# Graph attention and a mixture of experts: tile 1's attention ahead of tile 0's feed-forward, token sums off TensorE

## The chip, the cores and the metric

One core of one Trainium2 chip runs the whole program. The metric is the device time of one execution in microseconds (us).

## The reference

1354 tokens of 256 features pass through one graph attention layer and one feed-forward layer, with a residual each:

```python
h = layernorm(x) @ W
e = leaky_relu(h @ a[:F] + (h @ a[F:]).T, 0.2)
att = softmax(where(adj > 0, e, -1e12));  neg = -softmax(where(adj > 0, -e, -1e12))
x = x + elu(concat([att @ inp, neg @ inp]) @ wtrans)      # inp = layernorm(x)
flat = layernorm(layernorm(x)) * scale + bias
hs, he = swiglu(flat @ shared_in.T), swiglu(flat @ expert_in.T)
x = x + hs @ shared_out.T + b + sum_e comb[:, e] * (he @ expert_out[e].T)   # 2 of 8 experts of one group
```

## The kernel before

The tokens are cut twice. As columns of the scores and as values they are 11 blocks of 128 (`T`); as rows they are 11 tiles of 124 (`R`). Values V = inp @ wtrans (both halves) are made once for all tokens and kept as float16 pairs, a high part and a low part (`v_hi`, `v_lo`); so are all weights. Each product is three matmuls (high·high, high·low, low·high).

Start. DVE and GpSimd (POOL) make the layer norm's statistics in parts (`NORM_PARTS`), ACT and POOL scale the input (L592, L502), PE transposes it (L1138), ACT and DVE split it. With `wa_parts` (W·a) PE makes the scores' summands as columns (`st_cols`, L1146) and as rows (`st_row`, L1155). `token_sums` (L1162) multiplies the float32 input by ones for the mean of all tokens, which goes into column N of `inp_hi`/`inp_lo`: the last value block needs it. ACT copies the row of t out (L611), `columns` (from L835) scales the columns, and t as three bfloat16 rows goes by PE, ACT (L728) and a DMA (L414) into both mask buffers `madj[0]` and `madj[1]`.

A tile's attention has these steps. ACT makes the mask from the adjacency (`mask`, L580, L582); DVE takes the greatest t under the mask with either sign (`prepare_max`, L869, twice) and the shift (`prepare_shift`, L877 to L883); PE transposes it (`mrow_part`), ACT copies it (`mrow_copy`). Then for three units `u` of 4, 4 and 3 blocks: PE adds mask, t and shift (`shifts`, L1207), DVE adds ACT's `ramps` (`scores`, L896), ACT takes the exponential and the high part, POOL the low part (`lows`, L524), and PE multiplies with the values (`attend`). DVE divides and adds (`tail_start`, L904 to L914), ACT's `elu_part` and DVE's `tail_middle` and `tail_end` (L919 to L931, with POOL's L508) end in `y`, the feed-forward's normalised input. The feed-forward of a tile runs among the attention steps of the next: `flat_transposes` (L1232), gate, hidden layers, `swiglu`, `shared_out`, four `expert_pair`s.

Every engine's order is written out by hand. Between start and the repeated `tile(t)` stands a hand-ordered passage: `v_tile(0)` to `v_tile(10)` with tile 0's units between them, and then `tile(1, True)`, in which branches of `first` also place the last weights. Value blocks rotate over PSUM banks by

```python
V_BANK = [0, 4, 6, 7, 4, 6, 7, 4, 6, 7, 4]
if j >= 4: pe.wait_ge(vl_done, j - 2)
```

Weights come through six staging slots; slot n is loaded again when the low part of weight n is done (`low_done`). `BY_POOL` names those that POOL splits in three steps (L515 to L519); for the others ACT makes the high part (L587) and DVE the low part (L780). A `link` is a wait of an engine for its own instruction.

## Time and profile before

| | us |
|---|---|
| median of 3 runs (range) | 364.55 (364.41 to 364.88) |
| the profiled execution's own time | 364.94 |
| its span, first to last instruction | 363.1 |
| PE busy / DVE / ACT / POOL | 334.9 / 283.1 / 202.3 / 154.8 |

The span is 1.84 us shorter than that execution's time; the execution is 0.39 us above the median. Busy times add to the span only with the idle time of the same engine. PE is the matmul engine, PEld its weight loads, DVE VectorE, ACT ScalarE, POOL GpSimd, SP the queue of DMAs.

### The profile page before, as it was taken

What the parts mean: (1) busy time and instruction counts of PE and PEld (TensorE: products, weight loads), DVE (VectorE), ACT (ScalarE), POOL (GpSimd) and SP (SyncE); (2) the same over time, 40 slices, a digit from 0 to 9 for tenths busy, and PEclk for the clock granted to TensorE, in tenths of its full rate; (3) what the DMA queues carried; (4) which work ended last, traced back from release to release, by engine and by line L of the source; (5) the groups of instructions that cost most, each with busy time, mean ns of one, the idle gap of its engine ahead of it and who ended that gap; (6) DMA issues with size and microseconds to landing.
All of it is one profiled execution on the core that took longest, in us unless ns stands there. A gap on an engine that the chain in (4) does not pass through costs nothing.

```text
span 363.1 us, 7731 instructions
## 1 busy us (share of the span) xinstructions
PE 334.9 (92%) x2984; PEld 241.9 (67%) x2984; DVE 283.1 (78%) x734; ACT 202.3 (56%) x385; POOL 154.8 (43%) x143
## 2 busy tenths in 40 slices
PE   0899997299689999999999999999999999999996
PEld 0666564088349759669679579589488487597563
DVE  5836576899988968968978979779779779685564
ACT  2563887395438638538447467377287286361130
POOL 6640587058435416426336236146055055152120
PEclk9998999659999999999999999999999999999999
DMA  7931692802002003002002002002002000000000
GB/s 220 309 113 56 195 208 62 245 2 74 2 1 78 13 0 91 3 12 77 2 15 76 2 14 76 0 18 76 0 16 70 1 16 2 0 19 2 2 14 15
DMA packets 10393, 19.91 MB, mean 55 GB/s; under 512 B 1972, under 2 KB 7332, under 8 KB 10356
## 3 DMA queue, kind: packets, MB, share of 16 engines
q1 hardware_dynamic: 10356, 19.41, 18.9%
q8 instruction: 24, 0.39, 0.5%
q14 instruction: 13, 0.11, 0.1%
HBM read 18.01 MB, written 1.39 MB: 53 GB/s over the span
## 4 chain that ended last, share of the span: by engine, by line
PE 79%; DVE 10%; issue 3%; POOL 3%; ACT 3%; DMA 1%; SPq 0%; DVEq 0%
PE psum L1260 14%; PE psum L1296 10%; PE psum L1300 10%; PE psum L1297 10%; PE psum L1224 6%; PE psum L1219 6%; PE psum L1220 6%; PE psum L1207 3%; PE psum L1190 2%; PE psum L1162 2%; PE psum L1155 2%; DVE work L896 1%; DMA xall<-x 1%; PE psum L1277 1%; PE psum L1281 1%
## 5 line engine op out<-in xcount | busy, mean ns | idle before, releaser
L524 POOL TENSOR_TENSOR work<-work 128x992 f16<-128x992 f32 (+3 forms) x33 | 71.0, 2152 | 39.5 <-ACT work L633 39.5
L1296 PE MATMUL psum<-ew,h_hi 128*128 128x512 f16 x176 | 66.7, 379 | 3.5 <-ACT h_hi L661 2.8
L1297 PE MATMUL psum<-ew,h_hi 128*128 128x512 f16 x176 | 66.7, 379 | 0.0
L1260 PE MATMUL psum<-flat_hi,in_lo 128*128 128x124 f16 (+1 forms) x352 | 60.3, 221 | 0.0
L1260 PE MATMUL psum<-flat_lo,in_hi 128*128 128x124 f16 (+1 forms) x352 | 60.2, 221 | 0.0
L1260 PE MATMUL psum<-flat_hi,in_hi 128*128 128x124 f16 (+1 forms) x352 | 60.2, 221 | 0.0
L1219 PE MATMUL psum<-v_hi,work 128*128 128x257 f16 x242 | 54.9, 273 | 0.0
L1220 PE MATMUL psum<-v_lo,work 128*128 128x256 f16 x242 | 54.8, 273 | 0.0
L533 POOL TENSOR_TENSOR h_lo<-hid,h_hi 128x496 f16<-128x496 f32 (+1 forms) x22 | 30.4, 1380 | 35.0 <-ACT h_hi L661 35.0
L1300 PE MATMUL psum<-ew,h_lo 128*128 128x512 f16 x176 | 45.2, 379 | 0.0
L1012 DVE SCALAR_TENSOR_TENSOR acc_o<-psum,comb,acc_o 128x256 f32<-128x256 f32 x43 | 20.8, 483 | 28.8 <-PE psum L1300 28.5
L628 ACT ACTIVATE work<-work 128x992 f32<-128x992 f32 (+3 forms) x33 | 31.4, 951 | 15.7 <-DVE work L896 15.7
L896 DVE TENSOR_TENSOR work<-psum,ramp 128x496 f32<-128x496 f32 (+3 forms) x66 | 38.0, 617 | 0.6 <-ACT ramp L623 0.5
L648 ACT ACTIVATE flat<-psum,lnsb 128x128 f32<-128x128 f32 x22 | 8.9, 454 | 52.5 <-PE psum L1232 52.5
L1260 PEld LDWEIGHTS psum<-flat_hi,in_hi 128*128 128x128 f16 x352 | 36.0, 102 | 0.2
L623 ACT ACTIVATE ramp<-s_row,t_ramp 128x124 f32<-128x124 f32 (+1 forms) x121 | 36.1, 382 | 0.0
L1260 PEld LDWEIGHTS psum<-flat_lo,in_hi 128*128 128x128 f16 x352 | 35.2, 100 | 0.2
L1260 PEld LDWEIGHTS psum<-flat_hi,in_lo 128*128 128x128 f16 x352 | 35.3, 100 | 0.0
L869 DVE CUSTOM_DVE_ANT_0 ttr_out<-madj,t_row 128x1354 bf16<-128x1354 bf16 x22 | 34.4, 1562 | 0.0
L1224 PE MATMUL psum<-v_hi,work 128*128 128x257 f16 x242 | 32.1, 272 | 1.3 <-POOL work L524 1.3
L633 ACT ACTIVATE work<-work 128x992 f16<-128x992 f32 (+3 forms) x33 | 31.5, 956 | 1.0
L508 POOL TENSOR_TENSOR mv<-mv,neg_half 128x1 f32<-128x1 f32 x11 | 6.1, 553 | 59.5 <-DVE mv L925 59.5
(185 smaller groups left out, 687.4 us busy)
## 6 DMA issues: line engine op xcount, KB each, us to landing
adj_sb<-adj SPq DMA_DIRECT2D x11, 592.4 KB
stage<-ex_out SPq DMA_DIRECT2D x8, 512.0 KB, 4.8
out<-acc_o SPq DMA_DIRECT2D x11, 112.0 KB
xall<-x SPq DMA_DIRECT2D x1, 1120.0 KB
xall<-x SPq DMA_DIRECT2D x2, 512.0 KB, 5.2
stage<-sh_in SPq DMA_DIRECT2D x2, 512.0 KB, 9.7
stage<-ex_in SPq DMA_DIRECT2D x2, 512.0 KB, 10.8
adj_sb<-adj SPq DMA_DIRECT2D x10, 63.5 KB
```

The source lines that it names most:

```text
L524: nc.gpsimd.tensor_tensor(scored(p_lo[:, u], t, u), scored(prob[:, u % 2], t, u), scored(p_hi[:, u], t, u), ALU.subtract).then_inc(plo_don ...
L623: nc.scalar.activation(ramp[:, j, 0:r], s_row[:, i], ACT.Relu, bias=t_ramp[:, j:j + 1], scale=1.0 - SLOPE).then_inc(ramp_ready, 1)
L633: nc.scalar.activation(scored(p_hi[:, u], t, u), scored(prob[:, u % 2], t, u), ACT.Copy).then_inc(phi_done, 1)
L869: prep.link(nc.vector.tensor_tensor_reduce(out=ttr_out[:, :], in0=madj[t % 2][:, 0:N], in1=t_row[:, 0:N], scale=1.0, scalar=-2 * BIG, op0= ...
L896: nc.vector.tensor_tensor(o3, q3, ramp[:, j0:j0 + n, 0:rows(t)], ALU.subtract if s else ALU.add).then_inc(z_done, 1)
L1219: mm(acc_ps[s][:, 0:VW], lhsT=p_hi[:, u, s, i], rhs=v_hi[:, j0 + j, s, 0:VW], start=(j0 + j == 0), stop=False)
L1220: mm(acc_ps[s][:, 0:C], lhsT=p_hi[:, u, s, i], rhs=v_lo[:, j0 + j, s, :], start=False, stop=False)
L1224: ins = mm(acc_ps[s][:, 0:VW], lhsT=p_lo[:, u, s, j * P:(j + 1) * P], rhs=v_hi[:, j0 + j, s, 0:VW], start=False, stop=(j0 + j == T - 1))
L1260: ins = mm(bank[:, c * P:c * P + rows(t)], lhsT=a[:, w, k, cols], rhs=b[:, k, 0:rows(t)], start=(n == 0), stop=(n == len(terms) - 1))
L1296: mm(bank, lhsT=h_hi[:, 1, k, :], rhs=ew[:, 0, k, cols], start=(k == 0), stop=False)
L1297: mm(bank, lhsT=h_hi[:, 1, k, :], rhs=ew[:, 1, k, cols], start=False, stop=False)
L1300: ins = mm(bank, lhsT=h_lo[:, 1, k, :], rhs=ew[:, 0, k, cols], start=False, stop=(k == KH - 1))
```

## The change

- PE: `token_sums` is gone. Its sums are made as `row_sums` over the transposed input, two by ACT (an activation with an accumulator) and two by DVE (`tensor_reduce`); `mean` adds them. `st_cols` takes both parts of `wa` in one matmul of two columns, so a block has 8 matmuls for 12, and `columns` adds the two. 17 matmuls of ones (`keep_busy`, into an unused bank) stand ahead of the first transposes, and 3, 1, 1, 1 and 6 behind the second to sixth.
- V rotates over four banks (5, 4, 6, 7) in place of three; block j waits for low part j-3. `mrow_part(0)` has a bank of its own.
- Tile 1's `mask(1)` stands on ACT ahead of tile 0's first exponential, its maxima on DVE among tile 0's `scores`. Tile 1's attention (units 0, 1, 2) comes ahead of tile 0's feed-forward; a `first_tile` on each engine replaces `tile(1, True)`.
- Weight 4 goes from POOL to ACT and DVE, weight 1's and 4's split stand later; loads go in the order 6, 8, 9, 7, 10 to 13, and adjacency tiles 1 and 2 are loaded earlier. `NORM_PARTS` has four parts, and the pads of the masks are written by POOL in `mask_rows`, once each, between them and behind the scaling.

The repeated `tile(t)` from tile 2 on is unchanged. The diff, cut:

```diff
     BY_ACT_ROWS = 8
     X_PARTS = [(0, 2), (2, 6), (6, T - 1)]
-    NORM_PARTS = [(0, 2), (2, 6), (6, T)]
+    NORM_PARTS = [(0, 2), (2, 4), (4, 6), (6, T)]
     assert C == 256 and KH == 4 and E == 8 and T == 11 and LAST > 64 and 112 < LAST_R <= R
...
-        st_cols_ps = psum[:, 1, 0:2 * T]
-        sums_ps = psum[:, 1, 2 * T:2 * T + 2 * KC].rearrange("p (h k) -> p h k", h=2)
-
-        V_BANK = [0, 4, 6, 7, 4, 6, 7, 4, 6, 7, 4]
+        st_cols_ps = psum[:, 1, 0:4 * T].rearrange("p (t c h) -> p t c h", c=2, h=2)
+
+        V_BANK = [0, 5, 4, 6, 7, 5, 4, 6, 7, 5, 4]
         v_ps = [psum[:, n, :] for n in V_BANK]
         mrow_ps = f_ps[1].bitcast(F16)
+        first_mrow_ps = acc_ps[1].bitcast(F16)
+        fill_ps = f_ps[1]
...
-        BY_POOL = [2, 3, 4, 5, 10, 12]
+        BY_POOL = [2, 3, 5, 10, 12]
         BY_ACT_DVE = [n for n in range(len(weights)) if n not in BY_POOL]
...
-            load_weight(STAGES)
-            load_weight(STAGES + 1)
+            load_adj(1)
+            load_weight(6)
+            load_weight(8)
             sp.wait_ge(t_rows_done, 1)
...
                 sp.dma_start(m[T_PART:SHIFT, :], t_rows[:, :]).then_inc(t_rows_in, 16)
-            load_adj(1)
-            load_weight(STAGES + 2)
             sp.wait_ge(inp_ready, BY_ACT_ROWS)
...
                 sp.dma_start(xall[a:b, T - 1, :], x[(T - 1) * R + a:(T - 1) * R + b, :]).then_inc(x_rows, 16)
-            for n in range(STAGES + 3, len(weights)):
+            load_weight(9)
+            load_adj(2)
+            for n in (7, 10, 11, 12, 13):
                 load_weight(n)
-            load_adj(2)
...
+                nc.gpsimd.memset(m[0:R, N:N + 1], -FAR)
+                nc.gpsimd.memset(m[0:R, N + 1:NP], -BIG).then_inc(mask_pad, 1)
+
             for a, b in NORM_PARTS:
+                if b == T:
+                    mask_rows(madj[0])
                 pool.wait_ge(stats0, b)
...
-                if t == 1:
-                    weight_split(12)
                 rstd(t)
...
             weight_split(2)
-            pool.wait_ge(sums_ready, 1)
+            pool.wait_ge(inp_tr, T)
             pool.wait_ge(wa_ready, 1)
...
             lows(0, 0)
-            weight_split(4)
             lows(0, 1)
...
             weight_split(5)
+            lows(1, 0)
             rstd(0)
-            tile(1)
-            for t in range(2, T - 1):
+            lows(1, 1)
+            flat_low(0)
+            lows(1, 2)
+            weight_split(10)
+            hid_low(0, 0)
+            weight_split(12)
+            hid_low(0, 1)
+            rstd(1)
+            for t in range(2, T):
                 tile(t)
-            tile(T - 1)
             flat_low(T - 1)
...
+            def row_sums(h, k, n):
+
+                after(act, sums_ready, n)
+                nc.scalar.activation(summed[:, :], (inp_hi, inp_lo)[h][:, k, :], ACT.Copy, accum_out=row_sum[:, h, k:k + 1]).then_inc(sums_ready, 1)
+
             act.wait_ge(consts, 1)
...
+            def first_tile():
+                flat_part(0)
+                exps(1, 2)
+                highs(1, 2)
+                weight_hi(8)
+                route_exp(0)
+                tanhs(0, 0)
+                mask(2)
+                hid_high(0, 0)
+                cnt_copy(0)
+                weight_hi(9)
+                tanhs(0, 1)
+                hid_high(0, 1)
+                weight_hi(11)
+                weight_hi(13)
+                ramps(2)
+                mrow_copy(2)
+                elu_part(1)
+
             def tile(t, more):
                 f = t - 1
...
-            weight_hi(1)
+            row_sums(0, 1, 0)
             act.wait_ge(s_mm, 1)
             nc.scalar.activation(s_row[:, 0:512], s_ps, ACT.Copy, scale=1.0 / (X_SCALE * W_SCALE)).then_inc(rows_done, 1)
+            act.wait_ge(inp_l, T)
+            row_sums(1, 0, 1)
             v_high(0)
-            act.wait_ge(t_rows_tr, 1)
-            nc.scalar.activation(t_rows[:, :], t_rows_ps[0:3, 0:NP], ACT.Copy).then_inc(t_rows_done, 1)
             v_high(1)
...
             v_high(2)
+            act.wait_ge(t_rows_tr, 1)
+            nc.scalar.activation(t_rows[:, :], t_rows_ps[0:3, 0:NP], ACT.Copy).then_inc(t_rows_done, 1)
+            ramps(0, 4, 8)
+            v_high(3)
             mrow_copy(0)
-            v_high(3)
-            ramps(0, 4, 8)
             v_high(4)
+            mask(1)
             exps(0, 0)
...
             v_high(6)
-            weight_hi(6)
+            ramps(0, 8, T)
             exps(0, 1)
...
             v_high(7)
-            ramps(0, 8, T)
             v_high(8)
+            exps(0, 2)
+            highs(0, 2)
+            v_high(9)
+            ramps(1, 0, 4)
+            weight_hi(1)
+            weight_hi(4)
+            v_high(10)
+            mrow_copy(1)
+            ramps(1, 4, 8)
+            exps(1, 0)
+            highs(1, 0)
+            ramps(1, 8, T)
+            weight_hi(6)
+            elu_part(0)
+            exps(1, 1)
+            highs(1, 1)
             bias_high()
+            rest_of_s()
             weight_hi(7)
-            exps(0, 2)
-            v_high(9)
-            highs(0, 2)
-            v_high(10)
-            mask(1)
-            ramps(1)
-            mrow_copy(1)
-            elu_part(0)
-            rest_of_s()
-            weight_hi(8)
             act.wait_ge(ln_scaled, 1)
-            tile(1, True)
+            first_tile()
             for t in range(2, T - 1):
...
+
+                nc.vector.tensor_reduce(row_sum[:, h, k:k + 1], (inp_hi, inp_lo)[h][:, k, 0:N], AX_X, ALU.add).then_inc(dve_sums, 1)
+
+            row_sums(0, 0)
+
             def columns():
...
                 dve.wait_ge(st_cols_ready, 1)
-                nc.vector.tensor_scalar(st_col[:, :, :], st_cols_ps.rearrange("p (t s) -> p t s", s=2), 1.0 / (X_SCALE * W_SCALE),
-                                        None, ALU.mult).then_inc(tcols, 1)
+                link(nc.vector.tensor_scalar(st_col[:, :, :], st_cols_ps[:, :, :, 1], 1.0 / (X_SCALE * W_SCALE), None, ALU.mult))
+                nc.vector.scalar_tensor_tensor(out=st_col[:, :, :], in0=st_cols_ps[:, :, :, 0], scalar=1.0 / (X_SCALE * W_SCALE),
+                                               in1=st_col[:, :, :], op0=ALU.mult, op1=ALU.add).then_inc(tcols, 1)
                 dve.wait_ge(tcols, 1)
...
                 nc.vector.tensor_scalar(slope_s[:, :], st_col[:, :, 0], -SLOPE, None, ALU.mult)
-                dve.wait_ge(sums_ready, 1)
-                link(nc.vector.tensor_scalar(row_mean[:, :], sums_ps[:, 0, :], 1.0 / N, None, ALU.mult))
-                nc.vector.scalar_tensor_tensor(out=row_mean[:, :], in0=sums_ps[:, 1, :], scalar=1.0 / N, in1=row_mean[:, :],
-                                               op0=ALU.mult, op1=ALU.add).then_inc(row_mean_done, 1)
...
+            def first_tile():
+                scores(1, 2)
+                weight_lo(7)
+                gate_start(0, logit_ps)
+                gate(0)
+                swiglu(0, 0)
+                gate_end(0)
+                weight_lo(8)
+                swiglu(0, 1)
+                weight_lo(9)
+                prepare_start(2)
+                prepare_max(2, 0)
+                weight_lo(11)
+                prepare_max(2, 1)
+                prepare_shift(2)
+                add_shared(0)
+                tail_start(1)
+                weight_lo(13)
+                add_pair(0, 0)
+                tail_middle(1)
+                add_pair(0, 1)
+                tail_end(1)
+                add_pair(0, 2)
+
             def tile(t, more):
                 f = t - 1
...
+                dve.wait_ge(sums_ready, 2)
+                dve.wait_ge(dve_sums, 2)
+                link(nc.vector.tensor_tensor(row_mean[:, :], row_sum[:, 0, :], row_sum[:, 1, :], ALU.add))
+                nc.vector.tensor_scalar(row_mean[:, :], row_mean[:, :], 1.0 / N, None, ALU.mult).then_inc(row_mean_done, 1)
                 dve.wait_ge(row_mean_done, 1)
                 nc.vector.tensor_copy(inp_hi[:, :, N], row_mean[:, :]).then_inc(row_mean_done, 1)
...
-            weight_lo(1)
-            for j in range(4):
+            for j in range(3):
                 v_low(j)
             scores(0, 0)
-            v_low(4)
-            v_low(5)
+            v_low(3)
+            prepare_start(1)
+            prepare_max(1, 0)
             scores(0, 1)
-            v_low(6)
+            for j in range(4, 8):
+                v_low(j)
+            scores(0, 2)
+            prepare_max(1, 1)
+            prepare_shift(1)
+            row_sums(1, 1)
             mean()
+            v_low(8)
+            v_low(9)
+            weight_lo(1)
+            v_low(10)
+            scores(1, 0)
+            weight_lo(4)
+            tail_start(0)
+            scores(1, 1)
+            tail_middle(0)
+            dve.wait_ge(small_in, 9 * 16)
+            nc.vector.tensor_scalar(lnsb[:, :, :], lnsb[:, :, :], X_SCALE, None, ALU.mult).then_inc(ln_scaled, 1)
+            tail_end(0)
             weight_lo(6)
-            v_low(7)
-            v_low(8)
-            scores(0, 2)
...
+            def keep_busy(n):
+
+                for _ in range(n):
+                    mm(fill_ps, lhsT=fill[:, 0:P], rhs=fill[:, :], start=True, stop=True)
+
+            pe.wait_ge(fill_ready, 1)
+            keep_busy(17)
             pe.wait_ge(consts, 1)
...
-            def token_sums(h, tiles):
-
-                for k in range(KC):
-                    for t in tiles:
-                        ins = mm(sums_ps[:, h, k:k + 1], lhsT=inp[:, t, k * P:(k + 1) * P], rhs=ones_f[:, :], start=(t == tiles[0]), stop=(t == tiles[-1]))
-                return ins
-
             for t in range(TR):
                 inp_transpose(t)
-            token_sums(0, range(TR))
+                keep_busy((0, 3, 1, 1, 1, 6)[t])
             pe.wait_ge(wa_ready, 1)
...
             ins.then_inc(st_cols_ready, 1)
...
+            def first_tile():
+                attend(1, 0)
+                flat_transposes(0)
+                shifts(1, 2)
+                attend(1, 1)
+                pe.wait_ge(rows_done, 3)
+                low_done(pe, 1)
+                low_done(pe, 2)
+                low_done(pe, 3)
+                low_done(pe, 4)
+                gate_logits(0, logit_ps)
+                hidden(0, 0)
+                hidden(0, 1)
+                attend(1, 2)
+                counts(0)
+                low_done(pe, 5)
+                pe.wait_ge(bias_done, 2)
+                shared_out(0)
+                low_done(pe, 9)
+                expert_pair(0, 0)
+                expert_pair(0, 1)
+                mrow_part(2)
+                low_done(pe, 13)
+                low_done(pe, 12)
+                expert_pair(0, 2)
+
...
+            v_tile(2)
             pe.wait_ge(tcols, 3)
...
             ins.then_inc(t_rows_tr, 1)
-            v_tile(1)
-            v_tile(2)
-            mrow_part(0)
             v_tile(3)
             v_tile(4)
+            pe.wait_ge(t_rows_done, 1)
+            mrow_part(0)
+            v_tile(5)
             pe.wait_ge(t_rows_in, 32)
...
             shifts(0, 0)
-            v_tile(5)
             v_tile(6)
...
             pe.wait_ge(pads, 1)
+            pe.wait_ge(vl_done, 4)
             attend(0, 0)
+            shifts(0, 2)
             v_tile(8)
-            shifts(0, 2)
             v_tile(9)
...
             v_tile(T - 1)
+            pe.wait_ge(vl_done, T - 1)
+            mrow_part(1)
+            shifts(1, 0)
             pe.wait_ge(vl_done, T)
+            attend(0, 2)
+            shifts(1, 1)
             st_row(s_rest_ps[:, 0:512], 0, 1, T)
             st_row(s_rest_ps[:, 512:], 0, 2, T).then_inc(s_mm, 1)
-            attend(0, 2)
```

PE, the very start (L1162 sums tokens before; L1187 multiplies ones after; L1138 and L1203 are the same transposes). Before:

```order
L1138 MATMUL psum<-ident_f,work 128x128 x12
L1162 MATMUL psum<-ones_f,work 128x1 x12
L1146 MATMUL psum<-wa_parts,inp_hi 128x1
L1146 MATMUL psum<-wa_parts,inp_lo 128x1
L1146 MATMUL psum<-wa_parts,inp_hi 128x1 x2
```

Now:

```order
L1203 MATMUL psum<-ident_f,work 128x128 x2
L1187 MATMUL psum<-fill 128x512
L1203 MATMUL psum<-ident_f,work 128x128 x2
L1187 MATMUL psum<-fill 128x512 x6
L1211 MATMUL psum<-wa_parts,inp_hi 128x2
L1212 MATMUL psum<-wa_parts,inp_lo 128x1
```

The sums are gone, and matmuls of ones stand between transposes and columns.

DVE, from the first value blocks' low parts on (L1070, now L1121; L896, now L932, are scores; L869, now L905, a maximum; L780, now L810, a weight's low part). Before:

```order
L780 SCALAR_TENSOR_TENSOR in_lo<-stage,in_hi 128x1024
L1070 SCALAR_TENSOR_TENSOR v_lo<-psum,v_hi 128x512 x4
L896 TENSOR_TENSOR work<-psum,ramp 128x4x124 x2
L1070 SCALAR_TENSOR_TENSOR v_lo<-psum,v_hi 128x512 x2
L896 TENSOR_TENSOR work<-psum,ramp 128x4x124 x2
L1070 SCALAR_TENSOR_TENSOR v_lo<-psum,v_hi 128x512
```

Now:

```order
L1121 SCALAR_TENSOR_TENSOR v_lo<-psum,v_hi 128x512 x3
L932 TENSOR_TENSOR work<-psum,ramp 128x4x124 x2
L1121 SCALAR_TENSOR_TENSOR v_lo<-psum,v_hi 128x512
L307 MEMSET carrier 1x1
L905 ISA ttr_out,stat<-madj,t_row 128x1354
L905 ISA stat 128x1
L932 TENSOR_TENSOR work<-psum,ramp 128x4x124 x2
L1121 SCALAR_TENSOR_TENSOR v_lo<-psum,v_hi 128x512 x4
```

Tile 1's first maximum stands between tile 0's first and second scores, and weight 1 has left.

DVE, around tile 0's tail (L904 to L931, now L940 to L967). Before:

```order
L883 TENSOR_SCALAR mcol<-stat 128x2
L904 RECIPROCAL stat<-psum 128x1
L905 RECIPROCAL stat<-psum 128x1
L906 TENSOR_SCALAR tail_sb<-psum,stat 128x256
L907 SCALAR_TENSOR_TENSOR tail_sb<-psum,stat,tail_sb 128x256
```

Now:

```order
L1121 SCALAR_TENSOR_TENSOR v_lo<-psum,v_hi 128x512
L932 TENSOR_TENSOR work<-psum,ramp 128x4x124 x2
L810 SCALAR_TENSOR_TENSOR in_lo<-stage,in_hi 128x1024
L940 RECIPROCAL stat<-psum 128x1
L941 RECIPROCAL stat<-psum 128x1
L942 TENSOR_SCALAR tail_sb<-psum,stat 128x256
L943 SCALAR_TENSOR_TENSOR tail_sb<-psum,stat,tail_sb 128x256
```

Tile 1's first scores and weight 4 stand ahead of the tail, whose start came straight behind tile 1's shift before; tile 1's second scores stand between L950 and L955.

## Rows read from the trace of the kernel before

**Rows 1.** The page, span in 40 equal slices of 9.08 us, busy tenths
```profile
PE   0899997299689999999999999999999999999996
DVE  5836576899988968968978979779779779685564
```

**Rows 2.** Windows: stretch, its us, each engine's busy us (instructions), TensorE clock, DMA share, GB/s
```profile
32.00:60.00 28.00, 25.24 (x147) 13.79 (x146) 18.40 (x40) 20.34 (x36) 17.91 (x11) 0.94 0.59 150
60.00:106.00 46.00, 33.56 (x269) 24.61 (x267) 43.13 (x86) 25.74 (x50) 22.50 (x16) 0.85 0.22 64
```

**Rows 3.** Waits of DVE, 32 to 106 us: waiter, releaser, total us, times, longest
```profile
DVE v_lo L1070 <- ACT v_hi L615: 8.8, 7, 2.5
```

**Rows 4.** Timeline, PE, the start: start us, us, instruction, [idle before <- releaser]
```profile
13.92 5.12 PE L1162 MATMUL psum<-ones_f,work 128*128 128x1 f32 x24
22.99 0.63 PE L1155 MATMUL psum<-inp_hi,wa_parts 128*128 128x512 f16 x1
27.79 2.29 PE L1162 MATMUL psum<-ones_f,work 128*128 128x1 f32 x20
31.74 0.38 PE L1155 MATMUL psum<-inp_hi,wa_parts 128*128 128x512 f16 x1
```

**Rows 5.** Timeline, ACT: normalised input, the row of t, the three rows
```profile
15.33 0.60 ACT L592 ACTIVATE work<-xall,norm 128x256 f32<-128x256 f32 x1 [1.54 <-DVE norm L799]
27.99 1.30 ACT L611 ACTIVATE t_row<-psum 128x1354 f32<-128x1354 f32 x1 [0.75 <-PE psum L1155]
36.92 1.33 ACT L728 ACTIVATE t_rows<-psum 3x1408 bf16<-3x1408 bf16 x1
```

**Rows 6.** Timeline, DVE: tile 0 prepared and scored, then tile 1
```profile
29.46 1.57 DVE L869 CUSTOM_DVE_ANT_0 ttr_out<-madj,t_row 128x1354 bf16<-128x1354 bf16 x1
31.99 0.18 DVE L835 TENSOR_SCALAR st_col<-psum 128x22 f32<-128x22 f32 x1 [0.95 <-PE psum L1146]
35.87 0.17 DVE L883 TENSOR_SCALAR mcol<-stat 128x2 f16<-128x2 f32 x1
47.32 1.24 DVE L896 TENSOR_TENSOR work<-psum,ramp 128x496 f32<-128x496 f32 x2
48.48 0.68 DVE L1070 SCALAR_TENSOR_TENSOR v_lo<-psum,v_hi 128x512 f16<-128x512 f32 x1
49.08 0.31 DVE L1076 CAST inp_hi<-row_mean 128x2 f16<-128x2 f32 x1
59.27 0.77 DVE L1102 TENSOR_SCALAR lnsb<-lnsb 128x4 f32<-128x4 f32 x1
67.50 0.16 DVE L904 RECIPROCAL stat<-psum 128x1 f32<-128x1 f32 x1
71.96 1.25 DVE L896 TENSOR_TENSOR work<-psum,ramp 128x496 f32<-128x496 f32 x2
105.17 0.40 DVE L931 TENSOR_SCALAR tail_sb<-tail_sb,mv 128x256 f32<-128x256 f32 x1
```

**Rows 7.** Timeline, PE: first shifts, and tile 1's feed-forward input
```profile
42.12 0.59 PE L1207 MATMUL psum<-mrow,madj 128*128 128x248 f16 x4
105.63 0.44 PE L1232 MATMUL psum<-ident_f,tail_sb 128*128 128x128 f32 x2 [0.75 <-DVE tail_sb L931]
```

**Rows 8.** Timeline, SP queue: the three rows sent to the masks
```profile
38.28 1.48 SPq L414 DMA_DIRECT2D madj<-t_rows  x2
```

**Rows 9.** By source line, DVE: count, shortest/median/longest ns, first and last start
```profile
L780 DVE SCALAR_TENSOR_TENSOR ew<-stage,ew x6: 1214/1807/3044, 49.5 to 89.6; 128x1024 f16<-128x1024 f32 x6
L950 DVE TENSOR_SCALAR z<-gl,pen x22: 215/225/2094, 76.2 to 350.7; 128x4 f32<-128x4 f32 x22
L959 DVE TENSOR_TENSOR cmp_gt<-cmp_gt,cmp_eq x11: 224/224/2098, 79.2 to 352.4; 128x64 f32<-128x64 f32 x11
L965 DVE TENSOR_SCALAR cnt<-picked x11: 161/162/1191, 85.2 to 352.9; 128x16 f16<-128x16 f32 x11
L881 DVE SCALAR_TENSOR_TENSOR stat<-stat,slope_s,signs x11: 220/220/1093, 35.6 to 306.9; 128x2 f32<-128x2 f32 x11
```

116 lines of the change are left out of this document (35 added, 81 removed).

## The prediction

> **What bounds the kernel now.** I read the page's slices first [rows 1]. PE is at nine tenths from the thirteenth slice (109 us) on and dips only ahead of it: the repeated tiles are bound by PE, and nothing of them is changed. So the question is when that stretch begins. Its first instruction is tile 1's feed-forward transpose at 105.63, which had waited 0.75 us for DVE's L931 [rows 7]; behind it PE never stands idle until the end. Whatever brings L931 forward, PE having done its own by then, comes off the total one for one.
>
> The windows then tell who is the pacemaker ahead of that point [rows 2]. From 60 to 106 us DVE is busy 43.1 of 46.0 us, PE 33.6, ACT 25.7. From 32 to 60 us DVE is busy only 18.4 of 28, and most of its idle time, 8.8 us in seven waits, is for the high parts of value blocks [rows 3]. So DVE idles early and is full late, and tile 1's preparation and scores are in the full part. Ahead of 32 us the timeline shows PE in front: 5.12 us of token sums, then the t row's matmuls at 22.99, 2.29 us of sums again at 27.79 [rows 4].
>
> **Start.** The first sums end at 19.04 (13.92 + 5.12). The input of the seventh block was ready on ACT at 15.93 (15.33 + 0.60) [rows 5]. Without the sums PE goes on from there: 3.1 us gained, and not the whole 4.9 that PE spends on them. Five passes of columns with four matmuls fewer each give some 0.5 more (24 tiny float32 matmuls took 5.12 us, these float16 ones are put at 0.025 each). I take 3.6; the ends are 3.1 and 4.9. The t row's matmuls begin at 19.4, DVE's first maximum at 25.9 instead of 29.46. It takes 1.57 us, so `columns` begins at 27.5 instead of 31.99 [rows 6], since the second sums and a third of the column matmuls no longer stand ahead of it. From there to the shift was 3.9 us (31.99 to 35.87) and stays so: two steps for the mean go, one for adding the columns comes.
>
> The 29 filling matmuls: from 22.99 to 27.79 eighteen matmuls took 4.8 us, 0.27 each; 17 end near 6 us, ahead of the first transposes. At 0.63 each, the length of a single one in rows 4, they would end near 12. Either way the passage waits for the seventh block's input at 15.9, which hides them; so they cost nothing, and would cost their excess if that cover were gone. The finer `NORM_PARTS` and POOL's mask pads end behind the same cover. The second bank for `mrow` and the earlier DMAs cost nothing: the queue had nothing else to do between 26 and 38 us but wait.
>
> PE reaches the s row (31.74 before) at 25.3: 19.4 + 4.8 + 1.1 for 48 column matmuls. Then it needs 1.3 for that row, 3 x 1.3 for three value blocks and 0.7 for the transposes of the three rows, and is at 31.2. ACT has by then two token sums of 1.3 to 1.4 us (the nearest row is the 1.33 us activation of 1408 columns in rows 5), which stand behind the rows and not ahead of them. From L728's start (36.92) to the first shifts (42.12) it was 5.2 us, with the DMAs between (38.28 and 1.48 to issue) [rows 5, 7, 8]. In the trace PE did not wait there, so this is an upper bound; 3.8 (copy, issue, 1 us of landing) is the lower. I take 5.2, for a DMA that PE must now wait for: first shifts at 36.5 instead of 42.12.
>
> **Middle, on DVE, from 36.9.** Durations by rows 6: scores of four blocks 1.2 (47.32 to 48.48), a low part 0.6 (48.48 to 49.08), a maximum 1.6, a weight's low part 1.2 [rows 9]. In the new order: scores 1.2, low 0.6, maximum 1.6, scores 1.2, three lows 1.8, one wait for ACT 1.3 (the mean of rows 3, 8.8 over 7, since ACT now has tile 1's mask in there too), low 0.6, scores of three blocks 0.9, maximum 1.6, shift 0.8, a token sum on DVE 1.6, the mean 0.9, two lows 1.2, weight 1's low 1.2, low 0.6: 17.1, to 54.0. No row shows `tensor_reduce` over 1354 columns. By length the nearest is the maximum (1.57), which I take; at most it is twice that, at least a low part's 0.6. Tile 1's first scores then begin at 54.0, before at 71.96. That is no gain of 18 us: 9 us of DVE's work that stood ahead now stand behind.
>
> **From tile 1's scores to its L931.** Before 33.2 us (71.96 to 105.17). Added: tile 0's tail 4.5 (67.50 to 71.96), low parts of weights 4, 6 and 7, 3 x 1.2, and `lnsb` 0.8 (59.27), together 8.9. So 42.1, and L931 starts at 96.1 instead of 105.17. I round the gain down to 8.9, for a hop or two. It is made of filling DVE's early gaps and of 4.5 us of start, less 3.3 us of work that is new to DVE or has come to it (a token sum, weight 4, the addition in the mean). DVE's other token sum stands ahead of the first maximum, in idle time.
>
> Does another engine hold this back? PE had 25.2 + 33.6 = 58.8 us busy between 32 and 106 [rows 2], partly at the lower clock (0.85 of full on average in the second stretch), and gets 71 (25.3 to 96.1). ACT had 46.1 and gets some 4 more. POOL loses one weight of three steps. Value block j waits for low part j-3, three blocks back as before behind a rotation of four, and is not the last to come. The last weight, 13, waits for weight 7's low part and a DMA, and is needed by the third expert pair, whose 2.6 us lie beside DVE's last 4 us. If DVE is quicker than I say, this is late next.
>
> **Sum.** The profiled execution took 364.94 us (0.39 above the median of the three runs), its span 363.1. 364.94 - 8.9 = **356.0 us**.
>
> **A rule against it.** Some of DVE's full stretch is instructions that took many times their usual length. In rows 9, L950 took 2.09 us for 0.22, L959 2.10 for 0.22, L965 1.19 for 0.16, L881 1.09 for 0.22; the first three at 76 to 86 us in just this passage: 1.9 + 1.9 + 1.0 + 0.9 = 5.7 us. The sum keeps them as they are. The change moves tile 1's shift from behind tile 0's attention to about 48 us, right where by the same sum POOL starts tile 0's last low part and then weight 5. Should its three two-operand steps each lose what L881 lost at its longest (0.87), it is 2.6 us more, 358.6.
>
> [...]
>
> **Rivals.**
> 1. *Collision at tile 1's shift*: as just priced, 358.6; with the token sum at its upper bound (1.6 more) 360.2. For it: both engines are released by the same activation at about 48 us. Against: 1 us of difference and DVE is past. Chance 0.17.
> 2. *Few collisions*: with POOL a weight lighter and the gate at another place, DVE loses none of the 5.7 us: 350.3; half of them, 353.1. Against: POOL's low parts and weight splits still run beside the gate. Chance of below 352.5: 0.20.
> 3. *ACT becomes the pacemaker of the values*: two token sums stand ahead of the first high part and tile 1's mask ahead of the first exponential. Each further wait of rows 3's longest (2.5) comes off. With only the start's 4.5 us left, 360.4. Against: ACT is busy 50 of 71 us. Chance 0.10.
> 4. *The collisions multiply (slower)*: DVE now takes eight weights' low parts while POOL works; L780 took 3.04 at its longest against 1.21. Eight times 1.8, both shifts three times 0.87, the gate's 4.8: 24.4 us for 5.7 now. The kernel becomes slower once more than 5.7 + 8.9 = 14.6 us are lost in this passage; at two thirds of the worst, 16.3, it is 366.6. Against: the median of L780 is 1.81, half way only. Chance 0.05, and 0.01 for anything else that makes it slower.
>
> **Numbers.** My own case, 352.5 to 358.5, has 0.44; the others as given; the last 0.03 are for no change: the gains are given back wait by wait. A measurement can tell about 0.2% (0.7 us) from no change. Faster 0.91, same 0.03, slower 0.06. The range reaches down to all collisions gone and a DMA at its lower bound, 349.5, and up over rivals 1 and 3 to 361.0.
>
> **What would show it.** In the new profile: the first maximum near 25.9, `columns` near 27.5, first shifts near 36.5, tile 1's first scores near 54, L931 (now L967) near 96 with PE's transpose right behind it, and PE without idle time after. DVE's idle time between 32 and 60 down from 9.6 us to some 3. If PE waits at that transpose for something else, or the t row begins later than 21, or DVE's time from tile 1's scores to L967 is over 45 us, the step in question is wrong. An unbroken start but tile 1's scores later than 58 speaks for rivals 1 or 3.

## The result, and the profile after

| | before | after |
|---|---|---|
| median of 11 runs each (range), us | 364.44 (364.19 to 365.29) | 363.4 (361.09 to 364.23) |
| ratio of the means, 95% interval | | 0.9954 [0.9933, 0.9976] |
| profiled execution, its span | 364.94, 363.1 | 362.61, 360.9 |

The kernel is faster by 0.46% in the mean (1.7 us); the medians lie 1.0 us apart, the profiled executions 2.3, where 8.9 were forecast. Ratios here and below are of mean times, and the one of e11 leaves out its slowest execution (360.38 us), over 1.5% above its fastest. The slices of the page (9.02 us each) say where to look:

```profile
PE   7599939895789999999999999999999999999996
DVE  5966896999988968978979879779779779684564
PEclk9989995997699999999999999999999999999999
```

PE is at nine tenths from the thirteenth slice on, as before [rows 1]. Its dip in the eighth slice (2) is gone. There is one in the sixth (3, 45 to 54 us), the granted clock of the seventh is 5 tenths, and the tenth slice is a 5. From tile 1's feed-forward transposes to the end nothing changed: 363.1 - 105.63 is 257.5, and 360.9 - 103.43 is 257.5.

The timeline of PE, for the start, that dip and the transposes (columns as in [rows 4]):

```profile
35.66 0.60 PE L1265 MATMUL psum<-mrow,madj 128*128 128x248 f16 x4 [0.26 <-DMA madj<-t_rows]
...
54.23 0.58 PE L1247 MATMUL psum<-wt_hi,inp_hi 128*128 128x512 f16 x1 [5.62 <-DVE inp_lo L1133]
54.61 0.63 PE L1247 MATMUL psum<-wt_lo,inp_hi 128*128 128x512 f16 x1
...
103.43 0.44 PE L1290 MATMUL psum<-ident_f,tail_sb 128*128 128x128 f32 x2 [0.18 <-DVE tail_sb L967]
```

DVE's timeline, the counterpart of [rows 6]:

```profile
25.72 1.57 DVE L905 CUSTOM_DVE_ANT_0 ttr_out<-madj,t_row 128x1354 bf16<-128x1354 bf16 x1
...
27.34 0.18 DVE L874 TENSOR_SCALAR st_col<-psum 128x22 f32<-128x22 f32 x1
...
36.36 1.25 DVE L932 TENSOR_TENSOR work<-psum,ramp 128x496 f32<-128x496 f32 x2 [3.23 <-PE psum L1265]
...
44.73 0.99 DVE L932 TENSOR_TENSOR work<-psum,ramp 128x372 f32<-128x372 f32 x2
45.65 1.57 DVE L905 CUSTOM_DVE_ANT_0 ttr_out<-madj,t_row 128x1354 bf16<-128x1354 bf16 x1
...
47.52 1.61 DVE L915 SCALAR_TENSOR_TENSOR stat<-stat 128x2 f32<-128x2 f32 x1
49.16 0.97 DVE L917 SCALAR_TENSOR_TENSOR stat<-stat,slope_s,signs 128x2 f32<-128x2 f32 x1
50.16 0.17 DVE L919 TENSOR_SCALAR mcol<-stat 128x2 f16<-128x2 f32 x1
50.24 1.56 DVE L867 TENSOR_REDUCE row_sum<-inp_lo 128x1 f32<-128x1354 f16 x1
51.90 1.57 DVE L1128 TENSOR_TENSOR row_mean<-row_sum 128x2 f32<-128x2 f32 x1
...
53.91 0.17 DVE L1133 TENSOR_TENSOR inp_lo<-row_mean,inp_hi 128x2 f16<-128x2 f32 x1
...
57.61 0.69 DVE L1121 SCALAR_TENSOR_TENSOR v_lo<-psum,v_hi 128x512 f16<-128x512 f32 x1 [1.21 <-ACT v_hi L628]
59.05 1.26 DVE L932 TENSOR_TENSOR work<-psum,ramp 128x496 f32<-128x496 f32 x2 [0.75 <-ACT ramp L636]
...
102.97 0.40 DVE L967 TENSOR_SCALAR tail_sb<-tail_sb,mv 128x256 f32<-128x256 f32 x1
```

Up to 45.65 every mark lies within 0.9 us of its forecast: the first maximum at 25.72 for 25.9, `columns` at 27.34 for 27.5, the shifts at 35.66 for 36.5, tile 0's last scores at 44.73 where the same sum gives about 45.2. From there two things go wrong.

**The knot at 47 to 54 us.** POOL's timeline beside those rows:

```profile
47.51 1.60 POOL L530 TENSOR_TENSOR work<-work 128x744 f16<-128x744 f32 x1 [1.75 <-ACT work L646]
49.08 1.04 POOL L521 TENSOR_SCALAR so_hi<-stage 128x1024 f16<-128x1024 f32 x1
50.20 1.04 POOL L523 TENSOR_SCALAR stage<-stage 128x1024 f32<-128x1024 f32 x1
51.33 2.12 POOL L525 TENSOR_TENSOR so_lo<-stage,so_hi 128x1024 f16<-128x1024 f32 x1
```

L915 (0.16 us when free) ends at 49.13, POOL's L530 at 49.11. L917 (0.22) ends at 50.13, POOL's L521 at 50.12. The two-column addition L1128 (0.16) ends at 53.47, POOL's L525 at 53.45. Together DVE lost 3.6 us. This is rival 1, and more: behind the late shift stand the token sum and the mean, and PE's last value block (`v_tile(10)`) needs the mean. PE waited 5.62 us for L1133. After that idle time its matmuls came 0.43 us apart and not 0.22. The windows (columns as in [rows 2]) show the granted clock, 1.2 GHz (0.50) and not 2.4, until about 62 us:

```profile
52.00:58.00 6.00, 3.02 (x9) 1.11 (x10) 4.69 (x8) 1.02 (x3) 1.45 (x1) 0.54 0.11 14
58.00:62.00 4.00, 4.00 (x20) 2.82 (x21) 2.69 (x4) 2.62 (x6) 0.00 (x0) 0.50 0.30 111
```

DVE in turn waited 1.21 us for the last value block's high part and 0.75 us ahead of tile 1's first scores, which came at 59.05 for 54.0.

**The full stretch, 59.05 to 102.97.** 43.9 us for 42.1. DVE and POOL, the gate of tile 0:

```profile
75.12 1.44 DVE L992 TENSOR_TENSOR cmp_gt<-z 128x64 f32<-128x64 f32 x1
76.48 1.08 DVE L993 TENSOR_TENSOR cmp_eq<-z 128x64 f32<-128x64 f32 x1
77.59 1.09 DVE L994 TENSOR_TENSOR cmp_eq<-cmp_eq,earlier 128x64 f32<-128x64 f32 x1
78.72 2.18 DVE L995 TENSOR_TENSOR cmp_gt<-cmp_gt,cmp_eq 128x64 f32<-128x64 f32 x1
...
88.61 3.48 DVE L905 CUSTOM_DVE_ANT_0 ttr_out<-madj,t_row 128x1354 bf16<-128x1354 bf16 x1
```
```profile
74.82 1.65 POOL L530 TENSOR_TENSOR work<-work 128x744 f16<-128x744 f32 x1 [2.29 <-ACT work L646]
76.44 1.05 POOL L521 TENSOR_SCALAR ew<-stage 128x1024 f16<-128x1024 f32 x1
77.57 1.04 POOL L523 TENSOR_SCALAR stage<-stage 128x1024 f32<-128x1024 f32 x1
78.69 2.12 POOL L525 TENSOR_TENSOR ew<-stage,ew 128x1024 f16<-128x1024 f32 x1
```

Four DVE instructions of 0.22 us stand in a row, and each ends with one instruction of POOL: tile 1's last low part and then the three of `weight_split(10)`, which now run beside the gate. Counted over the stretch (duration less that of the same instruction when free) DVE lost 11.0 us: 4.9 in the four above, 1.8 in L1170, 0.9 in L1011, 1.5 in two low parts L810, 1.9 in the maximum.

### The profile page after: what moved, and what is told of

Read it like the earlier page. It is cut to its first block, busy times and chain, and to the rows that moved or that the text cites. A ratio compares the mean times of both kernels' runs of the same rounds, so it can differ in the third digit from the quotient of the medians.

```text
span 360.9 us, 7629 instructions
## 1 busy us (share of the span) xinstructions
PE 335.2 (93%) x2925; PEld 233.7 (65%) x2925; DVE 288.4 (80%) x741; ACT 205.1 (57%) x390; POOL 152.4 (42%) x141
## 3 DMA queue, kind: packets, MB, share of 16 engines
q1 hardware_dynamic: 10356, 19.41, 19.1%
## 4 chain that ended last, share of the span: by engine, by line
PE 77%; DVE 13%; ACT 5%; issue 3%; POOL 1%; DMA 1%; DVEq 0%
PE psum L1318 14%; PE psum L1354 10%; PE psum L1358 10%; PE psum L1355 10%; PE psum L1282 6%; PE psum L1277 6%; PE psum L1278 6%; PE psum L1265 3%; DVE ew L810 2%; PE psum L1220 2%; PE psum L1247 1%; PE psum L1336 1%; PE psum L1335 1%; PE psum L1339 1%; PE psum L1296 1%
## 5 line engine op out<-in xcount | busy, mean ns | idle before, releaser
L530 POOL TENSOR_TENSOR work<-work 128x992 f16<-128x992 f32 (+3 forms) x33 | 71.6, 2169 | 50.3 <-ACT work L646 50.3
L1354 PE MATMUL psum<-ew,h_hi 128*128 128x512 f16 x176 | 67.6, 384 | 3.7 <-DVE ew L810 3.7
L1355 PE MATMUL psum<-ew,h_hi 128*128 128x512 f16 x176 | 67.5, 384 | 0.0
L1318 PE MATMUL psum<-flat_hi,in_lo 128*128 128x124 f16 (+1 forms) x352 | 57.9, 217 | 0.0
L1318 PE MATMUL psum<-flat_lo,in_hi 128*128 128x124 f16 (+1 forms) x352 | 57.9, 217 | 0.0
L1318 PE MATMUL psum<-flat_hi,in_hi 128*128 128x124 f16 (+1 forms) x352 | 57.9, 217 | 0.0
L1277 PE MATMUL psum<-v_hi,work 128*128 128x257 f16 x242 | 56.0, 277 | 0.2 <-ACT work L646 0.2
L1278 PE MATMUL psum<-v_lo,work 128*128 128x256 f16 x242 | 55.9, 276 | 0.0
L539 POOL TENSOR_TENSOR h_lo<-hid,h_hi 128x496 f16<-128x496 f32 (+1 forms) x22 | 31.0, 1409 | 31.8 <-ACT h_hi L675 31.8
L1048 DVE SCALAR_TENSOR_TENSOR acc_o<-psum,comb,acc_o 128x256 f32<-128x256 f32 x43 | 20.8, 484 | 28.7 <-PE psum L1358 28.4
L641 ACT ACTIVATE work<-work 128x992 f32<-128x992 f32 (+3 forms) x33 | 31.4, 951 | 18.7 <-DVE work L932 18.7
L932 DVE TENSOR_TENSOR work<-psum,ramp 128x496 f32<-128x496 f32 (+3 forms) x66 | 38.1, 619 | 4.4 <-PE psum L1265 3.2
L905 DVE CUSTOM_DVE_ANT_0 ttr_out<-madj,t_row 128x1354 bf16<-128x1354 bf16 x22 | 36.3, 1650 | 0.0
L1318 PEld LDWEIGHTS psum<-flat_lo,in_hi 128*128 128x128 f16 x352 | 34.4, 98 | 0.2
L1318 PEld LDWEIGHTS psum<-flat_hi,in_lo 128*128 128x128 f16 x352 | 34.4, 98 | 0.0
L1282 PE MATMUL psum<-v_hi,work 128*128 128x257 f16 x242 | 32.7, 276 | 0.7 <-POOL work L530 0.7
L1358 PEld LDWEIGHTS psum<-ew,h_lo 128*128 128x128 f16 x176 | 17.2, 99 | 23.7 <-POOL h_lo L539 2.9
```

Source lines behind the costliest of these rows:

```text
L530: nc.gpsimd.tensor_tensor(scored(p_lo[:, u], t, u), scored(prob[:, u % 2], t, u), scored(p_hi[:, u], t, u), ALU.subtract).then_inc(plo_don ...
L905: prep.link(nc.vector.tensor_tensor_reduce(out=ttr_out[:, :], in0=madj[t % 2][:, 0:N], in1=t_row[:, 0:N], scale=1.0, scalar=-2 * BIG, op0= ...
L932: nc.vector.tensor_tensor(o3, q3, ramp[:, j0:j0 + n, 0:rows(t)], ALU.subtract if s else ALU.add).then_inc(z_done, 1)
L1277: mm(acc_ps[s][:, 0:VW], lhsT=p_hi[:, u, s, i], rhs=v_hi[:, j0 + j, s, 0:VW], start=(j0 + j == 0), stop=False)
L1278: mm(acc_ps[s][:, 0:C], lhsT=p_hi[:, u, s, i], rhs=v_lo[:, j0 + j, s, :], start=False, stop=False)
L1282: ins = mm(acc_ps[s][:, 0:VW], lhsT=p_lo[:, u, s, j * P:(j + 1) * P], rhs=v_hi[:, j0 + j, s, 0:VW], start=False, stop=(j0 + j == T - 1))
```

## The experiments

Each ratio is to the kernel before, run on the same chip at the same time. After, e1 to e4, e5 to e8 and e9 to e12 are four such groups, so kernels of different groups are better compared by ratio than by median (0.01 is 3.6 us). The columns from the fourth on are marks of one profiled execution each, in us. Where an edit adds or takes lines ahead of it, L967 has another number (L968 in e2).

| kernel | median (range) | ratio | tile 1's first scores | L967 | tile 1's transposes | span |
|---|---|---|---|---|---|---|
| before | 364.4 | 1 | 71.96 | 105.17 | 105.63 | 363.1 |
| after | 363.4 (361.1 to 364.2) | 0.9954 | 59.05 | 102.97 | 103.43 | 360.9 |
| e1 mean early | 358.7 (357.9 to 359.4) | 0.9834 | 54.26 | 98.30 | 98.76 | 356.2 |
| e2 POOL waits | 360.5 (358.6 to 362.5) | 0.9895 | 55.78 | 99.68 | 100.14 | 357.6 |
| e3 clock fill | 361.0 (359.5 to 361.2) | 0.9891 | 57.48 | 101.40 | 101.86 | 359.3 |
| e4 start only | 363.5 (362.8 to 364.9) | 0.9972 | 71.63 | 105.27 | 105.73 | 363.2 |
| e5 = e1 + e2 | 355.5 (354.8 to 358.8) | 0.9777 | 52.70 | 96.61 | 99.56 | 357.0 |
| e6 = e1, three banks | 361.6 (358.4 to 362.7) | 0.9904 | 58.44 | 102.31 | 102.77 | 360.2 |
| e7 = e1, no fill | 358.5 (356.7 to 360.0) | 0.9835 | 54.40 | 98.31 | 98.77 | 356.2 |
| e8 = e1, POOL free | 355.8 (355.7 to 356.9) | 0.9774 | 53.23 | 93.64 | 96.66 | 354.1 |
| e9 = e8, weights earlier | 357.5 (355.8 to 360.4) | 0.9817 | 53.30 | 96.37 | 96.83 | 355.7 |
| e10 = e8 + late fill | 353.9 (351.7 to 355.2) | 0.9700 | 55.01 | 95.55 | 96.01 | 353.5 |
| e11 = e5 + late fill | 356.6 (354.9 to 360.4) | 0.9771 | 55.46 | 99.39 | 101.27 | 358.7 |
| e12 = e9 + e2 | 357.1 (356.4 to 357.8) | 0.9794 | 54.10 | 96.84 | 97.30 | 354.8 |

Differences of these columns check the frame of the prediction. Span less transposes is 257.4 to 257.5 in every row but e9's (258.9, PE's clock was still half behind them, to 99.5). Scores to L967 is 43.9 to 44.0 in after, e1, e2, e3, e5, e6, e7 and e11, whatever stands ahead.

A mark also carries how early that execution's start was: the first maximum lies between 24.8 and 28.7 us over the profiles with the new start. For the middle, the passage from tile 0's first scores to tile 1's is the safer measure: 22.7 us in after, 18.6 in e1, 20.6 in e2, 21.1 in e3, 16.1 in e5.

**e1, the mean out of the knot.**

```diff
             for j in range(3):
                 v_low(j)
+            row_sums(1, 1)
+            mean()
             scores(0, 0)
...
             prepare_shift(1)
-            row_sums(1, 1)
-            mean()
```

> The changed kernel, with DVE's last token sum and the mean taken out from between tile 1's shift and the low parts of value blocks 8 and 9, and put ahead of tile 0's first scores, where DVE idled 3.2 us. Theory A (the mean, late behind a collided shift, holds the last value block, PE idles 5.6 us and falls to its lower clock): PE's wait for L1133 is gone, tile 1's first scores start at 53 to 54 us instead of 59.1, L967 4 to 5.5 us earlier, ratio to before 0.980 to 0.985. Rival B (the collisions of DVE with POOL set the pace and only move): tile 1's scores start earlier, but L967 by at most 1 us, ratio 0.992 to 0.996.

PE's wait for L1133 is gone, L915 and L917 still collide (L919 at 49.37), and tile 1's scores begin at 54.26. The ratio falls by 1.2% (4.4 us) against after. The 54.26 is not the forecast's 54.0 come true, as the edit does two things at once. It also takes the token sum and the mean, 3.75 us of DVE's time with the collision in it (50.24 to 53.99), out of the middle into idle time; their 2.5 us had been in the sum. And a new collision came in, in weight 1's low part:

```profile
50.65 3.10 DVE L810 SCALAR_TENSOR_TENSOR in_lo<-stage,in_hi 128x1024 f16<-128x1024 f32 x1
```

It takes 1.22 us when free. PE then waited 1.7 and 2.3 us for low parts of values, and its granted clock was 0.55 in the window of 52 to 58 us again.

**e2, POOL behind the shift.**

```diff
             lows(0, 1)
+            pool.wait_ge(mcol_ready, 2)
             lows(0, 2)
```

> The changed kernel, in which POOL waits for tile 1's shift before it starts tile 0's last low part and weight 5, so that they cannot meet the shift. Theory A with the collision as its first half: the shift takes 1 us instead of 3, the mean comes 2 to 3.5 us earlier, L967 2 to 3 us earlier, ratio 0.987 to 0.991. Rival: POOL's delayed part meets the mean's addition instead, nothing gained, ratio 0.995.

L919 stands at 46.80, with no collision ahead of it; the mean's steps still lost 1.5 us beside POOL, weight 1's low part 0.9, and PE waited 3.5 us. By the ratios it is 0.6% (2.2 us) less than after. With both edits:

> e1 with e2's edit on top: the mean early, and POOL waiting for tile 1's shift. If the collided shift (3 us for 1) is on the chain of its own: tile 1's scores 1 to 2 us earlier than e1's 54.3, ratio 0.978 to 0.981. If the shift's delay is hidden once the mean is away (DVE's low parts of blocks 8 to 10 then wait for ACT or PE): ratio as e1's, 0.983.

The ratio is 1.8% (6.5 us) below after's: the two edits add up (1.2 + 0.6), and so do they in the passage (4.1 and 2.1 us less than after, 6.6 with both). Its profiled execution, though, was of its slower ones: L967 at 96.61, the transposes 2.95 us behind. That place is taken up in e8.

**e3, the clock alone,** with matmuls inside PE's idle 5.6 us.

```diff
             attend(0, 1)
+            for _ in range(26):
+                mm(psum[:, 6, :], lhsT=fill[:, 0:P], rhs=fill[:, :], start=True, stop=True)
             v_tile(T - 1)
```

> The changed kernel with 26 matmuls of ones on PE in its 5.6 us wait ahead of the last value block; nothing else is moved. If the lower clock of PE behind that wait costs on the chain: granted clock 1.00 from 52 to 64 us, last value block 1.3 us and attention unit 2 about 1.4 us shorter, L967 2 to 2.7 us earlier, ratio 0.988 to 0.990, and less scatter between runs. If the clock is beside the chain: ratio 0.995, unchanged.

The windows of 52 to 58 and 58 to 62 us have a granted clock of 1.00, and tile 1's scores come 1.57 us earlier with the same late mean (L1133 at 54.01). So of the 5.05 us some 1.6 are the clock behind the idle time. The wait for the mean itself is as long as before, and DVE lost 3.6 us in its shift and mean here too. By the ratios it is 0.6% (2.3 us) less than after.

**e4, the start alone:** the token sums on ACT and DVE, the two-column matmuls, the filling matmuls, `NORM_PARTS` and the mask pads, in the order and the banks of before.

> The kernel before with the change's start alone: token sums on ACT and DVE, two-column matmuls, the filling matmuls, four norm parts, POOL's mask pads; the value banks and the order from the first value block on are those of before. If the start is worth what I read from the trace: columns at 27.4 us instead of 32.0, and 3 to 4.5 us of it left at the end, ratio 0.988 to 0.992. Rival (the sums on DVE and ACT give it back later, in the full stretch): ratio 0.996 to 1.000.

The first maximum is at 25.71, as in after, and nearly all of it is given back: DVE waits 6.4 us for high parts of values, the two steps of the mean take 1.79 and 2.01 beside POOL, a weight's low part 3.05, and tile 1's scores begin at 71.63 for 71.96. The start alone is worth 0.3% (1.0 us), not 4.5. What it is worth under the new order of tiles, no run shows.

**e6, three banks.** e1 with

```diff
-        V_BANK = [0, 5, 4, 6, 7, 5, 4, 6, 7, 5, 4]
+        V_BANK = [0, 4, 6, 7, 4, 6, 7, 4, 6, 7, 4]
...
-                if j >= 5:
-                    pe.wait_ge(vl_done, j - 3)
+                if j >= 4:
+                    pe.wait_ge(vl_done, j - 2)
```

> e1 with the value blocks back on three banks and the wait for low part j-2. If the fourth bank carries part of the gain (tile 1's first maximum stands between low parts 3 and 4, so PE would wait for it): PE waits of 1 to 2 us on v_lo, ratio 0.986 to 0.989. If as I predicted (three blocks back is not the last to come): ratio 0.983, unchanged.

It is 0.7% (2.6 us) slower than e1 by the ratios. PE waited 4.1 us in two waits for `v_lo`, and tile 0's second and third scores slipped to 41.88 and 50.01 (39.01 and 43.94 in e1). The fourth bank carries part of the gain, and I had costed it at nothing.

**e7, without the filling matmuls.** e1 with none of the 29.

> e1 without the 29 filling matmuls at the start. As predicted, hidden by the wait for the seventh block's input: they neither cost nor give anything at the end, ratio 0.982 to 0.984; the transposes of blocks 0 to 5 run at the lower clock. Rival (they keep the clock up for the passage that matters): first maximum 0.5 to 1.5 us later, ratio 0.985 to 0.987.

It takes the same time as e1 (0.9835 and 0.9834). The filling matmuls cost nothing, as forecast, and gave nothing that can be measured between runs that lie 3 us apart. The profile has more to say: its first maximum is 2.1 us later than e1's (27.09 for 24.97), and yet tile 1's scores begin at 54.40 for 54.26. The passage between is 16.6 us and not 18.6, although its instructions are the same. The difference lies in which engine is held. In e1 POOL's L530 and DVE's L915 both began at 46.72, and L915 took 1.61 us; here they begin as close together, too close for the marks to tell the first:

```profile
48.89 1.63 POOL L530 TENSOR_TENSOR work<-work 128x744 f16<-128x744 f32 x1 [1.75 <-ACT work L646]
...
52.75 3.11 POOL L525 TENSOR_TENSOR so_lo<-stage,so_hi 128x1024 f16<-128x1024 f32 x1
```
```profile
48.90 0.16 DVE L915 SCALAR_TENSOR_TENSOR stat<-stat 128x2 f32<-128x2 f32 x1
49.09 1.45 DVE L917 SCALAR_TENSOR_TENSOR stat<-stat,slope_s,signs 128x2 f32<-128x2 f32 x1
50.58 0.99 DVE L919 TENSOR_SCALAR mcol<-stat 128x2 f16<-128x2 f32 x1
...
52.67 1.21 DVE L810 SCALAR_TENSOR_TENSOR in_lo<-stage,in_hi 128x1024 f16<-128x1024 f32 x1
```

L915 got through and only the next two were held, so DVE reached weight 1 just ahead of POOL's L525 (52.67 and 52.75). Now POOL waits (3.11 us for 2.12) and DVE does not. In e1 POOL began at 50.54, DVE at 50.65, and it was DVE that took 3.10 for 1.22.

**e8, POOL out of the full stretch.** e1 with

```diff
-        BY_POOL = [2, 3, 5, 10, 12]
+        BY_POOL = [2, 3, 5]
```

and `weight_lo(10)`, `weight_lo(12)` on DVE ahead of those of 11 and 13 (their high parts are ACT's).

> e1 with weights 10 and 12 split by ACT and DVE instead of POOL: DVE gets 2.4 us more work, ACT 2.1, and POOL has only low parts to do beside the gate. If collisions with POOL set the pace of DVE's stretch from tile 1's scores to L967 (44.0 us, of them some 11 lost): L992 to L995, L1011 and L905 take their short times, some 8 to 9 us saved for 2.4 added, stretch 37.5 to 41, ratio 0.967 to 0.975. Rival (work, not collisions, sets it): stretch 46 to 47, ratio 0.989 to 0.992.

DVE has 2.4 us more of work there and is through in 40.4 us instead of 44.0. L993 to L995 are back at 0.21, 0.23, 0.23, and the maximum takes 2.49 for 3.48; L992 still takes 1.44, beside POOL's L530, which stays. But PE's timeline shows the rest of the gain lost:

```profile
90.73 0.61 PE L1356 MATMUL psum<-ew,h_hi 128*128 128x512 f16 x1 [4.27 <-DVE ew L810]
91.14 0.63 PE L1357 MATMUL psum<-ew,h_hi 128*128 128x512 f16 x1
...
96.66 0.39 PE L1292 MATMUL psum<-ident_f,tail_sb 128*128 128x128 f32 x2
```

The third expert pair had waited for weight 13 ("late next" in the prediction), ran at half the clock (granted 0.50 from 90 to 94 us), and now holds the transposes: DVE's L967 was at 93.64, 3.0 us earlier.

**e9, weights 12 and 13 earlier.** e8 with, on DVE and on PE,

```diff
                 weight_lo(11)
+                weight_lo(12)
+                weight_lo(13)
                 prepare_max(2, 1)
...
-                mrow_part(2)
...
                 expert_pair(0, 2)
+                mrow_part(2)
```

> e8_pool_free with the low parts of weights 12 and 13 on DVE ahead of the second maximum of tile 2, and PE's mrow_part(2) behind expert_pair(0, 2). In e8's trace PE stood 4.27 us before expert_pair(0, 2) for the low part of weight 13, ran it at half the clock (0.63 us between matmuls for 0.38), and came to tile 1's transposes at 96.66 although DVE's L967 began at 93.64. Theory: that wait and the clock behind it are all that was given back. Then the pair starts right behind the one before (near 86), the transposes at about 94 behind L967, and the kernel takes about 353.2 us where e8 took 355.8. Rival: something else holds PE at that place (a staging slot, ACT's high part of weight 13, which ends at 82.1 in e8), or DVE is later by what was moved: 355.3 to 356.5.

By the ratios it is 0.4% (1.6 us) slower than e8, with intervals that just overlap (to 0.9789, from 0.9784). The pair started at 88.93, now held 2.88 us by `add_shared` (L1030), which DVE reaches behind the maximum. My theory named one of two releasers. Nor is that all, for L967 itself slipped to 96.37, behind this wait of DVE:

```profile
94.23 0.42 DVE L955 SCALAR_TENSOR_TENSOR tail_sb<-tail_sb 128x256 f32<-128x256 f32 x1 [2.57 <-ACT tail_sb L653]
```
```profile
93.51 0.38 ACT L649 ACTIVATE mrow<-psum 128x256 f16<-128x256 f16 x1 [8.07 <-PE psum L1258]
93.79 0.41 ACT L653 ACTIVATE tail_sb<-tail_sb 128x256 f32<-128x256 f32 x1
```

ACT makes its part of tile 1's tail behind the copy of tile 2's `mrow`, and with `mrow_part(2)` moved behind the pair that copy came at 93.51 for 86.50 in e8. The edit's second half lost what the first was to win.

**e10, the clock alone at that place.** e8 with

```diff
                 mrow_part(2)
+                for _ in range(18):
+                    mm(psum[:, 0, :], lhsT=fill[:, 0:P], rhs=fill[:, :], start=True, stop=True)
                 low_done(pe, 13)
```

> e8_pool_free with 18 filling matmuls on PE between mrow_part(2) and the wait for weight 13, some 4 us of work in an idle time of 4.27 us. Theory: half of what is lost there is the lower clock behind the idle time. Then expert_pair(0, 2) still starts at 90.7, but takes 2.8 us and not 4.9, the transposes start at about 94.5 for 96.66, and the kernel takes about 353.6 us. Rival: the clock stays low for another reason (the work of DVE or the weights' loads), or the filling matmuls push the pair back by their own length: 355.8 or more.

```profile
88.42 3.83 PE L1386 MATMUL psum<-fill 128*128 128x512 bf16 x17
92.64 0.39 PE L1356 MATMUL psum<-ew,h_hi 128*128 128x512 f16 x1 [0.39 <-DVE ew L810]
...
96.01 0.44 PE L1292 MATMUL psum<-ident_f,tail_sb 128*128 128x128 f32 x2 [0.18 <-DVE tail_sb L967]
```

The pair runs at full clock though it starts later, PE is again ready when L967 is (95.55), and the ratio is the lowest of all, 3.0% below before and 0.7% below e8. This execution lost 3.3 us ahead of 55 us (L915 1.61 and weight 1's low part 3.10 beside POOL) and is still 0.5 faster than e8's, in which DVE was not held at either place (0.16 and 1.21).

**e11 and e12.**

> e5_both with 14 filling matmuls at the same place. e5's runs lie in two groups, 354.8 to 356.2 and 358.7 to 358.8, and the profiled one (358.69) is of the upper group: its transposes of tile 1 start at 99.56, 2.95 us behind L967 at 96.61, since expert_pair(0, 2) ran at half the clock. Theory: the two groups are runs with and without the lower clock at this place. Then all runs lie within 1.5 us of each other near 355, and none at 358.7. Rival: the groups come from something else (DMA timing, the start): runs at 358.7 are still there.

> e9_weights_earlier with POOL's wait for mcol_ready 2 ahead of lows(0, 2), as in e2 and e5. In e8's trace L917 and L919 took 1.45 and 0.99 beside POOL's lows(0, 2) and L521, 2.1 us more than free. Theory: with both gone scores(1, 0) starts at 52 to 52.5 for 53.23 and the kernel takes about 352.3 us. Rival: POOL's steps, only moved, meet DVE's low parts and weight 1 or 4 instead, as in e5 (1.86 and 2.43 for 1.22): the same time as e9.

e11 misses: runs from 354.9 to 360.4 remain, so the late clock is not what separates e5's runs, or not alone. Its profile is of the slowest one: the first input reached PE at 8.61 us (7.25 in e1), the t row's matmuls ran at half the clock from 21.30 (in e1 from 19.41, all at full clock), and the first maximum is at 28.67 (24.97). The late pair itself ran at full clock (0.22 us apart from 98.25), but the two pairs ahead of it had half the clock until 93.8, and the transposes stood 1.9 us behind L967. e12 missed its 352.3 us and equals e9 (0.9794 and 0.9817): with POOL waiting, the collisions moved to two low parts of weights (1.86 and 2.44 for 1.22), as its rival said, and DVE waited 2.2 us for ACT's part of the tail, as in e9.

## Why the prediction was wrong

The prediction gave 356.0 (349.5 to 361.0); the result is 363.4, slower than the range. The way (faster) was right, the size was not.

1. *What bounds the kernel.* Held. L967 released the transposes (0.18 us of waiting), and the 257.5 us behind them did not change.
2. *Start.* Held in size: 25.72, 27.34, 35.66 and 44.73 for 25.9, 27.5, 36.5 and 45.2. `tensor_reduce` took 1.56, by the row I had chosen, the maximum's. The 17 filling matmuls ended at 6.9 us, and no later one held anything up. From L756 (31.45), now the t rows' copy, to the shifts it was 4.2 us, between the bounds of 3.8 and 5.2; the "1 us of landing" in the lower one is shown by no run, and here the shifts came 1.4 us behind the end of the issue. As for "4.5 us of start" as a part of the gain, alone it is worth 1.0 us (e4).
3. *Middle, "17.1, to 54.0": the step that failed.* It was 59.05, and DVE's idle time between 32 and 60 us went from 9.6 to 6.9 us and not to 3. The passage began 0.5 us early and took 22.7 us for 17.1: collision at the shift 2.2 us, collision of the mean's addition 1.4, and 2.0 in DVE's waits for ACT at its end, 1.6 of them the lower clock behind PE's idle 5.62 us (e3). The sum had the mean on DVE as 0.9 us of work and never asked who waits for it; PE's last value block does, and ACT, DVE and the attention behind PE. It had the shift's collision as a rival at 0.17 and put it at nothing. e2 shows that collision by taking it away, e3 the clock. e1 and e5 (passages of 18.6 and 16.1 us) remove the wait for the mean too, but with 2.5 us of the sum's own work, so their 54.26 and 52.70 are not to be set against 54.0.
4. *"From tile 1's scores to its L931", 42.1.* It was 43.9. "The sum keeps them as they are" was wrong: what an instruction loses depends on what POOL does beside it. The sum had picked 5.7 us in four rows; with two low parts, L970, L877 and L879 it was 9.3 us in the passage before, and went to 11.0. These 1.7 us are nearly the whole 1.8. e8 shows that the losses can be taken out: 3.6 us less in spite of 2.4 more of work.
5. *"Value block j waits for low part j-3 ... is not the last to come."* This held for four banks. That the rotation itself was worth nothing did not: 2.6 us in e1's order (e6).
6. *Rivals.* Rival 1 came true at the place it gave and near its size (2.1 to 2.2 us lost at tile 1's shift in after, e1, e3 and e7 to e10, for 2.6), but it was priced alone, at 358.6; its price is also what waits behind the late instruction. Rival 2 is what e8 builds by hand. Rival 3 did not occur: DVE waited 2.5 us for high parts and PE never for ACT's sums. Rival 4, at 0.05, was nearer than its chance says: the 11.0 us of the full stretch and the 3.6 of the middle are 14.6 of its 24.4.

The Trainium skill, "SBUF — State Buffer", section "Who interferes with whom", says that a DVE instruction with two SBUF inputs contends with a POOL instruction that reads SBUF. By this rule one of the two engines waits at each such meeting, and the traces agree: L915, L917 and L1128 of the changed kernel each end within 0.02 us of a POOL instruction, e2 frees the first two by keeping POOL away, and e8 frees L993 to L995 by taking `weight_split(10)` away. The traces show more: at weight 1's low part the engine that starts first goes through, and 0.1 us decides it (e7 and e1). The prediction had weighed the collision at tile 1's shift at 0.17.

The parts add up: 5.05 + 1.8 is 6.85, less 0.2 for the hop that had been rounded off, against 362.61 - 356.0 = 6.6 in the profiled execution; the median lies another 0.8 higher. Executions of the new kernels lie 1 to 6 us apart where those of before lie within 1.1. The profiles show two sources. One is the start, where the t row's matmuls run at full or at half clock (first maximum at 24.97 in e1, 27.30 in e12). The other is which engine is held at the shift and at weight 1's low part: where L915 is held, the passage of the middle takes 18.6 to 18.7 us (e1, e10), where it goes through, 16.6 to 16.9 with the same instructions there (e7, e8, e9). The cleanest pair is e8 and e10: the same instructions until the late filling matmuls (88.4 us), tile 0's first scores at 36.34 in both, and tile 1's at 53.23 and 55.01. With one profile of each kernel, how much of the spread each source explains stays open.

## What to carry to other kernels

When a change brings an instruction forward, look up who waits for it and what the other engine of the pair does at the new time: a step of 0.2 us on DVE lost 0.7 to 2 us where POOL had started before it, and PE stood idle for 5.6 us where a chain hung on it. Moving such a step by 0.1 us can change which engine loses. A saving at the start counts only if every stage up to the gate can use it; run it alone before adding it to a sum. Behind waits of PE of 2.3 to 5.6 us here stood a second price, the half clock of what followed; matmuls into a free bank bought it back twice, in e3 and e10.

## What the runs showed of the hardware

- A custom DVE maximum over 1354 columns, 1.56 to 1.57 us when free, took 3.48 beside POOL's L525 and L539; POOL's L539, begun 2.0 us behind it, took 2.45 for 1.13. The two took turns: L525 ended at 90.67, the maximum at 92.09, L539 at 93.08.
- Starts 0.1 us apart decided who waits: at weight 1's low part DVE took 3.10 us and POOL 2.12 with POOL first (e1, e10), DVE 1.21 and POOL 3.11 to 3.12 with DVE first (e7, e8).
- `tensor_reduce` of 1354 float16 columns took 1.56 us beside POOL's L523 (50.20 to 51.24) and lost nothing. One input alone does not explain that: `tensor_scalar` with one tensor input did lose beside POOL's L521 (L919 0.99 us for 0.17 in e7 and e8).
- Idle times of PE of 5.62 and 4.27 us were each followed by matmuls 0.43 us apart (granted clock 0.50); the same matmuls behind filling ones came 0.22 apart. (The 0.63 and 0.38 in e9's expectation are the lengths of single matmuls, not their distances.)
